# A comparison with and without a summed side output, in the loop over edges of a graph attention layer

## The chip, the cores and the metric

The kernel runs on one core of a Trainium2 chip. The metric is the device time of one execution in microseconds (us). Five engines work side by side, each through its own list of instructions in order: TensorE (PE in the rows, its weight loads PEld), VectorE (DVE), ScalarE (ACT), GpSimd (POOL) and SyncE (SP). They wait for each other through semaphores. Transfers are issued from SP, ACT and POOL and carried by 16 DMA engines.

## The reference, cut to what matters

A layer of graph attention over 12,500 nodes of 128 features and 212,500 edges, sorted by their target node `dst`:

```python
h = relu(layernorm(x))
q = h @ Wq.T + bq;  v = h @ Wv.T + bv           # per node
k = edge_attr_128 @ Wk.T + bk                   # per edge, 8 heads of 16
qs, qd = q[src], q[dst]
in_m, out_m, diag_m = sum(qs * k), sum(qd * k), sum(qs * qd)      # per edge and head
score = (segsoftmax(in_m/4, dst) + segsoftmax(out_m/4, dst) + segsoftmax(diag_m/4, dst)) * edge_weight1**lam
out = x + leaky_relu(segment_sum(score * v[dst], dst) @ Wo.T + bo, 0.1)
```

For every edge two rows of the table of queries are wanted: `q[src]`, which can be any row, and `q[dst]`, which changes slowly, since the edges are sorted by it.

## The kernel before

The kernel has three stages. The node pass (to about 150 us) makes the layer norm, q and v, and writes them to tables in HBM. The edge pass (to about 2230 us) goes over all edges. The output pass fetches the sums of each node and projects them.

The edge pass is a loop of 104 units, each of four groups, so 416 groups; a group is 4 tiles of 128 edges, 512 edges in all. A unit's code is written out by hand for each engine, in an order that puts the work of two or three neighbouring groups between each other (`unit` in each engine's block). In one group:

- GpSimd fetches `q[src]`: `fetch_sources` issues four gathers, one for each tile (line 135, an indirect DMA that reads 128 row numbers from `idx_sb` and fetches as many rows of `q_tab` into `qsrc`). There are 8 buffers of a group each (`RING`), so that a group's gathers may be issued once TensorE has turned the group 8 places earlier (`qs_turned`). TensorE turns the fetched tiles (line 811, `qs_ps`).
- SyncE loads `window`, 128 neighbouring rows of `q_tab` for each tile, in which all targets of the tile lie. To pick each edge's own row, VectorE makes a one-hot mask (`pick_mask`, line 1017): `near_sb` holds for each edge the place of its target in the window, the same on all 128 partitions, and it is compared with `node_col`, the partition's number. TensorE multiplies window and mask (line 802), which gives `q[dst]`, turned, in `qd_ps`.
- TensorE makes the keys (line 791, `k_ps`); ScalarE copies keys and `q[dst]` from PSUM to `kq` (lines 902, 908); VectorE makes the three products (`products`, lines 1027 and 1031), and TensorE sums them over the heads (line 782, `lg_ps`).

Once in a unit VectorE makes the running maximum (`running_max`, lines 1042 to 1053) and the running sums (`running_sums`, lines 1058 and 1063), which ScalarE exponentiates between; once in a unit it also makes two small masks that find the last edge of each node (`make_marks`, line 1103, a comparison of `ramp` with a column, and line 1105, which has two inputs in SBUF). In the unit that comes last, VectorE unpacks these counts (lines 1157 to 1173).

VectorE's order in a group is: products, the mask for the group two places later, then what the unit asks for once. `pick_mask` waits for `near_in` (its table's load) and for `qd_ready`, so that the mask's buffer, one of two, is free. TensorE's `pick` waits for `onehot_ready`, which the mask raises.

Of the kernel before, what the change touches and what calls it, by code (L numbers as in the profile page):

```python
# [17 lines left out]
ALU = mybir.AluOpType  # L18
# [6 lines left out]
P = 128  # L25
# [41 lines left out]
def need(eng, sem, n):  # L67

    if not isinstance(n, int) or n > 0:
        eng.wait_ge(sem, n)  # L70


def gnn_kernel(nc, x, idx, dst_ext, tile_first, ea, dist, wqvT, bqv, wkT, bk, woT, bo, lam,
# [12 lines left out]
    with ExitStack() as ctx:  # L86
# [62 lines left out]

        nodes_done = node_pass(nc, locals())  # L150
        edges_done = edge_pass(nc, locals())
        out_pass(nc, locals())

# [399 lines left out]
def edge_pass(nc, env):  # L553
    ident, wk_sb, bk_col, heads, node_col, nid, ramp, tri, shifts = (env[k] for k in (
        "ident", "wk_sb", "bk_col", "heads", "node_col", "nid", "ramp", "tri", "shifts"))
# [8 lines left out]
    with ExitStack() as ctx:  # L564
        def sb(name, shape, dt=F32):
            return ctx.enter_context(nc.sbuf_tensor(name, shape, dt))
# [4 lines left out]
        sem = env["sem"]  # L571
        ea_sb = sb("ea_sb", [P, QUAD, SUP * P])
        near_sb = sb("near_sb", [P, QUAD, SUP, P], BF16)
        picked = sb("picked", [P, 2])
        pa_sb = sb("pa_sb", [P, QUAD, A + 1, W1])
        window = sb("window", [P, RING, GRP, F])
        onehot = sb("onehot", [P, 2, GRP * P])
# [425 lines left out]
        def _(dve):  # L1003
# [7 lines left out]
            def pick_mask(h, q, m):  # L1011
                n = NG * (QUAD * h + q) + m
                p, g = (q + m // NG) % QUAD, m % NG
                if g == 0:
                    dve.wait_ge(near_in[p], 16 * (h + (q + m // NG) // QUAD + 1))
                need(dve, qd_ready, n - 1)
                nc.vector.tensor_scalar(onehot[:, m % 2, :].rearrange("p (j i) -> p j i", j=GRP),  # L1017
                                        near_sb[:, p, :, :].rearrange("p (j g) i -> p g j i", g=NG)[:, g, :, :],
                                        node_col[:, 0:1], None, ALU.is_equal, ALU.add, accum_out=picked[:, m % 2:m % 2 + 1]
                                        ).then_inc(onehot_ready, 1)  # L1020

            def products(h, q, g):
# [46 lines left out]
            def unit(h, q):  # L1069
                v = scanned(h, q)  # L1070
                p, n = (q - 1) % QUAD, h + (q + QUAD - 1) // QUAD
                for g in range(NG):
                    if is_last(h, q) and g == 2:
                        running_sums(v, p, 1 - q % 2)
                    products(h, q, g)
                    if exists(h, q, g + 2):
                        pick_mask(h, q, g + 2)
                    if g == 0 and v is not None:
                        running_max(v, p, n, 1 - q % 2)
                    if g == 2 and has_marks(h):  # L1080
                        make_marks(h, q)
                    if g == 3 and v is not None and not is_last(h, q):
                        running_sums(v, p, 1 - q % 2)
                    if g == 3 and has_marks(h):
                        take_marks(h, q)
                    if isinstance(h, int) and h == NQUAD - 1:
                        if (q, g) == (0, 1):
                            total_marks()
                        if (q, g) == (0, 3):
                            take_totals()  # L1090
                        if (q, g) == (1, 3):
                            open_words()
                        if (q, g) == (2, 3):
                            count_inside()
# [140 lines left out]
            def place():  # L1235
# [50 lines left out]
                nc.vector.tensor_copy(last_i[:, 1:NN], at).then_inc(edge_step, 1)  # L1286

            pick_mask(0, 0, 0)
            pick_mask(0, 0, 1)
            over_units(unit)  # L1290
            running_max(NCOL - 1, QUAD - 1, NQUAD, 1)
# [275 lines left out]
```

## Time and profile before

| what | value |
|---|---|
| time, median of 3 runs (lowest to highest) | 2386.73 us (2380.41 to 2390.81) |
| time of the profiled execution | 2379.95 us |
| its span, first to last instruction | 2378.1 us |
| busy: PE, DVE, ACT, POOL | 76%, 76%, 39%, 71% |
| granted clock of TensorE, share of full speed | 0.874 |
| data moved | 522.77 MB, 220 GB/s |

The span leaves 1.9 us of the profiled execution's time outside. A share of busy time counts an engine's instructions alone: time that an engine spends between two of them without waiting for anything that the profile shows is called "issue" and is not in it. In the rows, L1017 is line 1017 of the kernel before.

### The profile page before, as it was taken

How to read it: one execution, taken by the hardware profiler on the slowest of the kernel's cores; microseconds unless marked ns; L12 is line 12 of the kernel's file. 1: busy time of each engine (PE TensorE's matmuls, PEld its weight loads, DVE VectorE, ACT ScalarE, POOL GpSimd, SP SyncE). 2: the span in 40 equal slices, each digit the busy share in tenths (PEclk: the TensorE clock that was granted, in tenths of full speed). 3: DMA queues.
4: the chain of work that ended last, by engine and by line, in shares of the span. 5: the costliest groups of instructions: out<-in, count | busy, mean ns of one | idle time of the engine just before them, and what ended most of it. 6: DMA issues, size and time to landing. Idle time of an engine off the chain costs nothing. (4 is left out here: it accounts for less than half of the span.)

```text
span 2378.1 us, 39358 instructions
## 1 busy us (share of the span) xinstructions
PE 1806.5 (76%) x11148; PEld 1121.5 (47%) x11148; DVE 1816.2 (76%) x3163; ACT 922.7 (39%) x1931; POOL 1694.5 (71%) x1775
## 2 busy tenths in 40 slices
PE   3668887878777778778777787787788777778287
PEld 3644544445444444444544544454444444444154
DVE  5559987777777787777778787877777778878556
ACT  4514444434433343444334343443434434343112
POOL 1267777777777777777777777777777777777375
PEclk9879988888999998998889888989889989998667
DMA  5699877777777777777778777777777777774345
GB/s 189 184 306 267 263 229 224 231 223 231 231 225 224 228 230 224 226 227 222 223 218 243 212 232 219 230 229 224 227 229 234 228 224 231 228 224 124 112 146 170
DMA packets 437174, 522.77 MB, mean 220 GB/s; under 512 B 85789, under 2 KB 305313, under 8 KB 436962
## 3 DMA queue, kind: packets, MB, share of 16 engines
q1 hardware_dynamic: 299922, 228.18, 32.3%
q10 hardware_dynamic: 80592, 179.23, 22.9%
q0 software_dynamic: 56448, 112.85, 18.1%
q8 instruction: 94, 1.54, 0.3%
q14 instruction: 118, 0.97, 0.1%
HBM read 435.41 MB, written 84.57 MB: 219 GB/s over the span
## 5 line engine op out<-in xcount | busy, mean ns | idle before, releaser
L135 POOL DMA_INDIRECT qsrc<-q_tab,idx_sb x1664 | 1592.2, 957 | 578.8 <-issue 505.2
L802 PE MATMUL qd_ps<-onehot,window 128*128 128x128 f32 x3328 | 527.5, 310 | 72.6 <-DVE onehot L1017 67.2
L908 ACT COPY kq<-qd_ps 128x512 f32<-128x512 f32 x416 | 243.1, 584 | 862.8 <-PE qd_ps L802 857.8
L811 PE MATMUL qs_ps<-ident,qsrc 128*128 128x128 f32 x1664 | 291.2, 303 | 362.6 <-DMA qsrc<-q_tab,idx_sb 361.7
L802 PEld LDWEIGHTS qd_ps<-onehot,window 128*128 128x128 f32 x3328 | 475.5, 220 | 144.5 <-issue 135.9
L1031 DVE TENSOR_TENSOR prod<-qs_ps,kq 128x1024 f32<-128x1024 f32 x416 | 505.3, 1215 | 24.3 <-PE qs_ps L811 23.1
L791 PE MATMUL k_ps<-ea_sb,wk_sb 128*128 128x512 f32 x832 | 490.8, 675 | 10.0 <-DMA ea_sb<-in_ea 10.0
L1027 DVE SCALAR_TENSOR_TENSOR prod<-k_ps,bk_col,kq 128x512 f32<-128x512 f32 x416 | 309.7, 744 | 205.4 <-PE lg_ps L782 195.7
L811 PEld LDWEIGHTS qs_ps<-ident,qsrc 128*128 128x128 f32 x1664 | 211.2, 156 | 454.1 <-issue 447.2
L902 ACT ACTIVATE kq<-k_ps,bk_col 128x512 f32<-128x512 f32 x416 | 285.9, 687 | 196.5 <-PE k_ps L791 144.9
L782 PE MATMUL lg_ps<-prod,heads 128*32 128x384 f32 x3328 | 360.1, 505 | 0.5 <-DVE prod L1031 0.5
L1017 DVE TENSOR_SCALAR_CACHE_REDUCE onehot<-near_sb,node_col 128x512 f32<-128x512 bf16 x416 | 305.7, 735 | 4.7 <-DMA near_sb<-near_tab 4.7
L843 PEld LDWEIGHTS t_ps<-ident,sums 128*128 128x128 f32 x936 | 116.1, 152 | 221.1 <-issue 214.0
L782 PEld LDWEIGHTS lg_ps<-prod,heads 128*32 128x32 f32 x3328 | 66.2, 109 | 271.8 <-issue 153.8
L1063 DVE TENSOR_TENSOR_SCAN sums<-max_ps,terms 128x387 f32<-128x387 f32 x208 | 189.0, 950 | 3.6
L843 PE MATMUL t_ps<-ident,sums 128*128 128x128 f32 x936 | 177.1, 301 | 6.1 <-DVE sums L1063 4.0
L932 ACT COPY rows<-t_ps 128x384 f32<-128x384 f32 x312 | 148.9, 477 | 81.5 <-PE t_ps L843 71.6
L791 PEld LDWEIGHTS k_ps<-ea_sb,wk_sb 128*128 128x128 f32 x832 | 148.5, 223 | 10.1 <-issue 10.1
L1042 DVE TENSOR_TENSOR_SCAN max_ps<-pa_sb,lg_ps 128x387 f32<-128x387 f32 x104 | 100.2, 964 | 42.5 <-ACT terms L915 41.0
L144 POOL DMA_INDIRECT st<-state,last_i x98 | 92.9, 948 | 31.6 <-issue 31.6
L1114 DVE TENSOR_TENSOR found<-t_ps,found 128x198 f32<-128x198 f32 x100 | 34.9, 349 | 88.1 <-PE t_ps L823 88.1
L1048 DVE TENSOR_TENSOR diffs<-lg_ps,sums 128x384 f32<-128x384 f32 x104 | 58.0, 558 | 57.0 <-ACT sums L920 57.0
(170 smaller groups left out, 1170.0 us busy)
## 6 DMA issues: line engine op xcount, KB each, us to landing
ea_sb<-in_ea ACTq DMA_DIRECT2D x416, 256.0 KB, 3.7
window<-q_tab SPq DMA_DIRECT2D x1664, 64.0 KB
state<-rows ACTq DMA_DIRECT2D x104, 576.0 KB
near_sb<-near_tab SPq DMA_DIRECT2D x104, 512.0 KB
pa_sb<-pa_tab SPq DMA_DIRECT2D x104, 258.0 KB
qsrc<-q_tab,idx_sb POOLq DMA_INDIRECT x1664
xs<-in_x SPq DMA_DIRECT2D x15, 448.0 KB, 5.7
q_tab<-qs SPq DMA_DIRECT2D x14, 448.0 KB, 2.5
```

The lines of the kernel that those rows point to most:

```text
L135: pool.indirect_dma_start(out=qsrc[:, r, j, :], out_offset=None, in_=q_tab, in_offset=bass.IndirectOffsetOnAxis(ap=idx_sb[:, q, g * GRP + ...
L782: t = nc.tensor.matmul(lg_ps[2 * SUP * j:2 * SUP * (j + 1), :, 1:W1], heads[:, g, :], prod[:, m % 2, :, j * P:(j + 1) * P], start=g == 0, ...
L791: nc.tensor.matmul(k_ps[:, m % 2, :], wk_sb[:, :], ea_sb[:, p, g * GRP * P:(g + 1) * GRP * P], start=True, stop=True).then_inc(k_ready, 1)
L802: t = nc.tensor.matmul(qd_ps[:, at], window[:, r, j, :], onehot[:, m % 2, at], start=True, stop=True)
L811: t = nc.tensor.transpose(qs_ps[:, m % 2, j * P:(j + 1) * P], qsrc[:, r, j, :], ident[:, :])
L843: t = nc.tensor.transpose(t_ps[:, a * P:(a + 1) * P], sums[:, b, k, a, 1:W1], ident[:, :])
L902: nc.scalar.activation(kq[:, m % 2, 0, :], k_ps[:, m % 2, :], ACT.Identity, bias=bk_col[:, 0:1]).then_inc(k_copied, 1)
L908: nc.scalar.copy(kq[:, m % 2, 1, :], qd_ps[:, :]).then_inc(qd_copied, 1)
L1017: nc.vector.tensor_scalar(onehot[:, m % 2, :].rearrange("p (j i) -> p j i", j=GRP), near_sb[:, p, :, :].rearrange("p (j g) i -> p g j i", ...
L1027: nc.vector.scalar_tensor_tensor(out=prod[:, g % 2, 2, :], in0=k_ps[:, g % 2, :], scalar=bk_col[:, 0:1], in1=kq[:, g % 2, 1, :], op0=ALU.a ...
L1031: nc.vector.tensor_tensor(prod[:, g % 2, 0:2, :], qs_ps[:, g % 2, :].unsqueeze(1).to_broadcast([P, 2, GRP * P]), kq[:, g % 2, :, :], ALU.m ...
L1063: s = nc.vector.tensor_tensor_scan(sums[:, b, k, :, :].rearrange("p a i -> p (a i)"), max_ps[:, :, :].rearrange("p a i -> p (a i)"), terms ...
```

## The change

The comparison of line 1017 loses its second operation (`ALU.add`) and with it the column `accum_out`, into which it summed its result over the free dimension. Nobody reads the column, so its tile `picked` goes too. The mask in `onehot` keeps its values, and every instruction its place in the order; lines behind the removed one move up by one. In the build of before, the summing form is two instructions on VectorE (a comparison, and one that writes the sum); the plain form is one.

```diff
@@ -571,7 +571,6 @@
         sem = env["sem"]
         ea_sb = sb("ea_sb", [P, QUAD, SUP * P])
         near_sb = sb("near_sb", [P, QUAD, SUP, P], BF16)
-        picked = sb("picked", [P, 2])
         pa_sb = sb("pa_sb", [P, QUAD, A + 1, W1])
         window = sb("window", [P, RING, GRP, F])
         onehot = sb("onehot", [P, 2, GRP * P])
@@ -1016,7 +1015,7 @@
                 need(dve, qd_ready, n - 1)
                 nc.vector.tensor_scalar(onehot[:, m % 2, :].rearrange("p (j i) -> p j i", j=GRP),
                                         near_sb[:, p, :, :].rearrange("p (j g) i -> p g j i", g=NG)[:, g, :, :],
-                                        node_col[:, 0:1], None, ALU.is_equal, ALU.add, accum_out=picked[:, m % 2:m % 2 + 1]
+                                        node_col[:, 0:1], None, ALU.is_equal
                                         ).then_inc(onehot_ready, 1)
```

## Rows read from the trace of the kernel before

**Rows 1.** The page: busy time of the engines, and POOL in 40 slices.
```profile
PE 1806.5 (76%) x11148; PEld 1121.5 (47%) x11148; DVE 1816.2 (76%) x3163; ACT 922.7 (39%) x1931; POOL 1694.5 (71%) x1775
POOL 1267777777777777777777777777777777777375
```
**Rows 2.** Groups by line, POOL: busy us, mean ns | idle before, ended by.
```profile
L135 POOL DMA_INDIRECT qsrc<-q_tab,idx_sb x1664 | 1592.2, 957 | 578.8 <-issue 505.2 <-DMA q_tab<-qs 61.5 <-PE qs_ps L811 11.5
```
**Rows 3.** Line 135 alone: ns min/median/max, first and last start.
```profile
L135 POOL DMA_INDIRECT qsrc<-q_tab,idx_sb x1664: 940/945/3822, 99.0 to 2207.6; - x185
```
**Rows 4.** Order of time, POOL: start us, us, what [idle before <-releaser].
```profile
1002.37 0.94 POOL L135 DMA_INDIRECT qsrc<-q_tab,idx_sb  x1 [0.30 <-PE qs_ps L811]
1003.62 0.95 POOL L135 DMA_INDIRECT qsrc<-q_tab,idx_sb  x1 [0.30 <-issue]
```
**Rows 5.** Waits of the whole trace: us in total, times, longest.
```profile
PE qs_ps L811 <- DMA qsrc<-q_tab,idx_sb: 361.7, 142, 5.7
...
PE qd_ps L802 <- DVE onehot L1017: 67.2, 47, 5.9
...
POOL qsrc L135 <- PE qs_ps L811: 11.5, 36, 0.8
```
**Rows 6.** Groups by line and form, DVE.
```profile
L1017 DVE TENSOR_SCALAR_CACHE_REDUCE onehot<-near_sb,node_col 128x512 f32<-128x512 bf16 x416 | 305.7, 735 | 4.7 <-DMA near_sb<-near_tab 4.7
...
L1058 DVE TENSOR_TENSOR terms<-terms,pa_sb 128x384 f32<-128x384 f32 x104 | 58.8, 565 | 1.0 <-ACT max_ps L925 1.0
...
L531 DVE TENSOR_TENSOR pa<-dist_sb,keep 128x1664 f32<-128x1664 f32 x1 | 1.9, 1881 | 0.0
...
L439 DVE TENSOR_SCALAR keep<-dist_sb,lam 128x1664 f32<-128x1664 f32 x1 | 1.1, 1086 | 0.0
L442 DVE TENSOR_SCALAR dist_sb<-dist_sb 128x1664 f32<-128x1664 f32 x1 | 1.0, 1027 | 0.0
```
**Rows 7.** Line 1103 alone: ns min/median/max, first and last start.
```profile
L1103 DVE TENSOR_SCALAR at_row<-ramp,mark_row x104: 276/282/510, 162.1 to 2127.9; 128x128 bf16<-128x128 f32 x104
```
**Rows 8.** Order of time, near 1504 us.
```profile
1503.94 0.74 DVE L1017 TENSOR_SCALAR_CACHE_REDUCE onehot<-near_sb,node_col 128x512 f32<-128x512 bf16 x1
1504.61 0.08 DVE L1017 DVE_READ_ACCUMULATOR onehot<-near_sb,node_col 128x1 f32 x1
1504.61 0.28 DVE L1103 TENSOR_SCALAR at_row<-ramp,mark_row 128x128 bf16<-128x128 f32 x1
1504.81 0.62 DVE L1105 SCALAR_TENSOR_TENSOR under<-ramp,mark_col,delta 128x396 bf16<-128x396 f32 x1
1504.89 1.36 POOL L135 DMA_INDIRECT qsrc<-q_tab,idx_sb  x1 [0.30 <-issue]
```
**Rows 9.** Order of time, near 1587 us.
```profile
1586.78 0.28 DVE L1103 TENSOR_SCALAR at_row<-ramp,mark_row 128x128 bf16<-128x128 f32 x1
1586.88 0.99 POOL L135 DMA_INDIRECT qsrc<-q_tab,idx_sb  x1 [0.30 <-issue]
```
**Rows 10.** Order of time, near 1524 us.
```profile
1523.94 0.34 DVE L1103 TENSOR_SCALAR at_row<-ramp,mark_row 128x128 bf16<-128x128 f32 x1
1524.03 0.94 POOL L135 DMA_INDIRECT qsrc<-q_tab,idx_sb  x1 [0.30 <-issue]
```
**Rows 11.** Order of time, near 1081 us.
```profile
1080.90 0.74 DVE L1017 TENSOR_SCALAR_CACHE_REDUCE onehot<-near_sb,node_col 128x512 f32<-128x512 bf16 x1
1081.08 0.95 POOL L135 DMA_INDIRECT qsrc<-q_tab,idx_sb  x1 [0.30 <-issue]
...
1081.56 0.51 DVE L1103 TENSOR_SCALAR at_row<-ramp,mark_row 128x128 bf16<-128x128 f32 x1
```
**Rows 12.** Order of time, in the last unit.
```profile
2174.49 1.90 POOL L135 DMA_INDIRECT qsrc<-q_tab,idx_sb  x1 [0.30 <-issue]
2175.29 0.98 DVE L1161 TENSOR_SCALAR bits<-bits 128x1584 int32<-128x1584 int32 x1
...
2176.70 3.82 POOL L135 DMA_INDIRECT qsrc<-q_tab,idx_sb  x1 [0.30 <-issue]
```

## The prediction

> **What bounds the kernel now.** I read the page first. PE and DVE are the busiest at 76%, POOL has 71% [rows 1], and nothing there names a bound. POOL's slices do: an unbroken row of sevens through the whole edge pass, the mark of an engine that never has to wait. The groups by line settle it. POOL's 1664 gathers hold it for 1592.2 us, and of the 578.8 us idle before them 505.2 are "issue", time in which it waited for nothing; 61.5 are the wait for the table of q before the first one, and only 11.5 are put down to TensorE's turning [rows 2]. The order of time shows what "issue" is: a gather of 0.94 us, a gap of 0.30 us, the next, 1.25 us behind, and where the gap is put down to TensorE (at 1002.37) it is the same 0.30 [rows 4]. So those 11.5 us, over 36 gaps with one of 0.8 us among them [rows 5], are hardly waits either. 1664 gathers at 1.25 us are 2080 us; they run from 99.0 to 2207.6 + 0.94 = 2208.5, 2109.5 us [rows 3]. All but some 30 us of the edge pass is POOL putting out gathers back to back, and the others follow: TensorE waits 361.7 us for gathered rows, while it waits 67.2 us for masks [rows 5]. The edge pass ends when POOL's row of gathers ends, and what comes behind it has no mask left in it.
>
> The rest of the 30 us matters here. The median gather takes 945 ns, the longest 3822 [rows 3], the mean 957 [rows 2]: 1592.2 - 1664 x 0.945 = 19.7 us of stretched gathers. At 1504.89 one takes 1.36 us [rows 8]. Something lengthens gathers without a semaphore, and it is VectorE.
>
> **The change, part by part.**
>
> *VectorE's own time.* Today the mask takes 735 ns, and the next instruction starts 0.67 us after it (1503.94 to 1504.61); the accumulator's write of 0.08 us starts with that next one and adds nothing [rows 8]. The plain form shows twice over 1664 elements, at 1027 ns and, with its number from a column as the mask has it, at 1086; over 128 elements, line 1103, from f32 to bf16 and with a column, it has a median of 282 [rows 6, 7]. The last two give (1086 - 282) / 1536 = 0.523 ns an element and 215 ns fixed. The two-input form takes (1881 - 565) / 1280 = 1.03 ns an element [rows 6]. So the plain form runs at twice the rate, and neither mixed types nor the column stop it. The mask: 512 x 0.523 + 215 = 483 ns; I take 486, as its fixed part is known to some ns only. It goes from 735 to 486 ns: 249 ns x 416 = 104 us off VectorE. On the end of the kernel this is worth 0: POOL's gathers cover it, none waits for VectorE, and even the 67.2 us that TensorE waits for masks lies beside them. If that cover were gone, up to 67 us could be had. Behind the last gather no mask starts, so nothing is gained there either (at most one mask's 0.25 us ahead of it).
>
> *What the new form does to POOL.* Line 1103 is a plain comparison that already runs beside the gathers once a unit, and its rows show the two at the same door, in both directions:
>
> - A gather that starts while it runs is late. At 1586.88 the gather takes 0.99, line 1103 having ended at 1587.06 [rows 9]: it ends 0.81 us behind the comparison's end, and so does the one of 1.36 us behind line 1105's end at 1505.43 (0.82) [rows 8], an operation with two inputs in SBUF. A gather so needs something at 0.945 - 0.815 = 0.13 us after its start, and gets it only when the VectorE operation ends.
> - At 1523.94 line 1103 starts 0.09 us ahead of the gather; there the gather keeps its 0.94 and VectorE is late (0.34) [rows 10]. So 0.10 us ahead is about the point where the comparison wins.
> - At 1081.56, 0.48 us into a gather, line 1103 takes 0.51 instead of 0.28 [rows 11]: the gather holds the door then, and VectorE waits. That costs nothing here.
> - At 2175.29 a plain operation of 0.98 us was there first. It ends at 2176.27 and the gather, of 1.90 us, at 2176.39, 0.12 us behind it [rows 12].
>
> The Trainium skill, SBUF — State Buffer, section "Who interferes with whom", names the door: a port pair that VectorE and GpSimd share as an exclusive lock, which a `tensor_scalar` can take by its two-port mode, but "not the form that also writes out its accumulator". The trace agrees: at 1080.90 the summing form of line 1017 starts 0.18 us ahead of a gather and runs 0.56 us into it, and the gather takes its usual 0.95 [rows 11].
>
> So the change puts 416 operations that hold the door where 104 short comparisons [rows 7] and the two-input operations of lines 1105 and 1058, one of each a unit, do now. The price of one: it delays the next gather if it starts between 0.486 - 0.13 = 0.36 and 0.10 us ahead of that gather, a window of 0.26 in 1.25 us, by 0 to 0.26, mean 0.13 us. If masks start at any point of the 1.25 us alike, that is 0.21 x 0.13 x 416 = 11.4 us. Later in a gather, between 0.34 and 0.48 us after its start, a mask ends up to 0.97 us in and the gather 0.12 us behind that, so up to 0.14 us late, mean 0.07: 0.14 / 1.25 x 0.07 x 416 = 3.3 us. Together 14.7 us, all on the path, since POOL has no slack.
>
> The bounds. Below: if all masks fell clear of the windows the cost is 0; and since the marks' operations follow the mask in the third group, their own stretches can shrink or grow. Of the 19.7 us, 2.9 + 1.0 us belong to the two gathers of rows 12, which no mask touches; if half of the other 16 went, that would be -8 us. Above: the last bullet's 0.12 us is one row; if a gather held back there must redo the rest of its 0.945 from about 0.70 us, masks that start from 0.21 to 0.48 us in cost 0 to 0.27 us, 0.216 x 0.135 x 416 = 12 us in place of 3.3, 23 us in all. If masks kept step with the gathers inside the first window, each could cost 0.13: 54 us. I take 15 us, the evenly spread one with the row's own value, since two units show masks that start 0.95 and 0.18 us ahead of a gather [rows 8, 11], no fixed step, and this is nearest to the rows.
>
> *The tile `picked`.* 8 bytes a partition go, and what lies behind moves by as much. Cost 0: if it changed a transfer, the gathers' period would still cover it.
>
> Sum: the profiled execution 2379.95 + 15 = 2395 us. The median of the runs lies 6.8 us above that execution, so the forecast for the median is 2386.7 + 15 = 2401.7, say 2402 us, 0.6% up. About 0.5% (12 us) is what a measurement of this kernel can tell from no change.
>
> **The rivals.**
>
> 1. *Hidden anyway, 2387 us.* Either the plain form over four strided bf16 rows does not run at two elements a cycle and never takes the door, or the masks fall where gathers don't mind. For the first speaks that none of the rows reads bf16; against it, line 1103 writes it. For the second: after a wait for gathered rows, VectorE's mask comes at a fixed delay to a gather, and one waiting VectorE more often keeps step more often. Its own range is -8 to +8 us.
> 2. *Faster, 2374 us.* The place is the third group of a unit, where lines 1103 and 1105 follow the mask, and the fourth, with line 1058, all holders of the door. If the shorter mask moves these out of the windows, the gathers lose most of their stretches, up to some 13 us, while the masks themselves fall clear. It decides if stretches saved exceed stretches added; 208 operations against 416 speak against it.
> 3. *The lock is wholesale, 2421 us.* If a gather cannot start at all while a mask runs, and a mask that starts in the 0.30 us gap holds it back to the mask's end, 0.24 x 416 = 101 masks delay a gather by 0.19 to 0.49 us, mean 0.34: 34 us. Rows 10 and 11 speak against it, since a gather and a comparison overlap for most of their time. The Trainium skill, same section, has the pair held "for the whole instruction", which would be this case; the sum goes by the rows.
>
> That the gain of VectorE shows up after all (TensorE's 67 us) would need POOL to have waited, and its gaps say no.
>
> **How the numbers follow.** The forecast's mechanism 0.58, with an own range of 2392 to 2414; rival 1 0.24, rival 2 0.05, rival 3 0.13. Above 2398.7 (slower by over 0.5%) lie about seven tenths of the forecast's case, 0.41, and rival 3 with 0.13: 0.54. Faster by over 0.5% is most of rival 2 and a little of rival 1: 0.05. The rest, 0.41, is within 0.5%. The range takes in the forecast's case, the upper part of rival 1 and the lower of rival 3: 2385 to 2422.
>
> **What would show it.** Line 1016's mask at about 0.49 us with no accumulator instruction, some at 0.7 us where a gather holds the door. VectorE's busy time down by about 100 us. The gathers' median still 945 ns and their gap 0.30, but their mean up from 957 to about 966, with 90 to 140 gathers stretched by 0.05 to 0.3 us and ending 0.81 us behind a mask's end. The last gather starts at about 2222 in place of 2207.6, and the time behind it is unchanged. Wrong would be: a mask at 0.73 us (rival 1, first form), a mean gather still at 957 (rival 1, second form), a mean under 950 (rival 2), or gathers stretched to the end of every mask that meets them (rival 3).

## The result and the profile after

The changed kernel takes 2409.64 us (median, 2406.41 to 2417.78), the kernel before 2387.37 us (2380.41 to 2390.81) in the runs made beside it: a ratio of 1.010, with a 95% interval of 1.0086 to 1.0115, or 22 us more. Forecast were 2402 us, in a range of 2385 to 2422.

Which part of the page moved? Busy time by engine, and POOL's slices, after:

```profile
PE 1804.7 (75%) x11148; PEld 1128.8 (47%) x11148; DVE 1718.9 (71%) x2747; ACT 923.1 (38%) x1931; POOL 1718.5 (71%) x1775
POOL 1267777777777777777777777777777777777375
```

Against [rows 1], VectorE has 97 us less to do, and 416 instructions fewer; POOL has 24.0 us more to do with the same number of instructions. The groups of both by line (columns as in rows 2), and then each line alone (as in rows 3):

```profile
L135 POOL DMA_INDIRECT qsrc<-q_tab,idx_sb x1664 | 1616.2, 971 | 582.0 <-issue 510.0 <-DMA q_tab<-qs 62.8 <-PE qs_ps L810 8.8
...
L1016 DVE TENSOR_SCALAR onehot<-near_sb,node_col 128x512 f32<-128x512 bf16 x416 | 208.2, 501 | 5.0 <-DMA near_sb<-near_tab 5.0
```
```profile
L135 POOL DMA_INDIRECT qsrc<-q_tab,idx_sb x1664: 940/945/3817, 100.4 to 2234.8; - x185
...
L1016 DVE TENSOR_SCALAR onehot<-near_sb,node_col x416: 467/477/715, 145.9 to 2232.5; 128x512 f32<-128x512 bf16 x139
```

The mask fell from a mean of 735 to one of 501 ns, with a median of 477. A gather still takes 945 ns at the median, but its mean rose from 957 to 971 ns [rows 2, 3]: the whole of POOL's 24.0 us is gathers that were stretched. The span grew by 28.5 us, from 2378.1 to 2406.6. The first gather starts 1.4 us later, the stretch from first to last gather start grew from 2108.6 to 2134.4 us (25.8: the 24.0, and 1.8 in gaps), and what comes behind is 1.3 us longer. These profiled executions lie 28.8 us apart (2379.95 and 2408.79) and the medians 22.3, since the one of before was a short one. The last gather starts at 2234.8, where the prediction had about 2222.

Two stretches of the timeline after show the two kinds that the prediction counted (start, duration, what):

```profile
185.53 0.48 DVE L1016 TENSOR_SCALAR onehot<-near_sb,node_col 128x512 f32<-128x512 bf16 x1
185.72 1.10 POOL L135 DMA_INDIRECT qsrc<-q_tab,idx_sb  x1 [0.30 <-issue]
...
211.20 1.01 POOL L135 DMA_INDIRECT qsrc<-q_tab,idx_sb  x1 [0.30 <-issue]
211.62 0.48 DVE L1016 TENSOR_SCALAR onehot<-near_sb,node_col 128x512 f32<-128x512 bf16 x1
```

At 185.53 a mask starts 0.19 us ahead of a gather and ends at 186.01; the gather ends at 186.82, 0.81 behind it. At 211.62 a mask starts 0.42 us into a gather and ends at 212.10; the gather ends at 212.21, 0.12 behind it once rounding is allowed for. These two distances, 0.82 and 0.12 us, mark who held a gather back. In each trace, all 1664 gathers were gone through and each stretch was put down to the VectorE operation whose end lies 0.82 us ("early") or 0.12 us ("late") ahead of the gather's end, within 0.01 us. The table has the sums in us, each as time beyond 0.945 us a gather, in some places with the number of gathers in brackets. "Mask" is the comparison in whatever form the run has it, "product" and "marks" are its neighbours on VectorE. The column "rest" is the starting phase, the count unpacking of the last unit, and what fits nobody.

| kernel | mask, early | mask, late | product (line 1058 before) | marks (line 1105 before) | rest | all |
|---|---|---|---|---|---|---|
| before | 0 | 0 | 4.2 | 10.2 | 5.3 | 19.7 |
| after | 14.1 (101) | 4.1 (53) | 13.7 (36) | 4.3 (29) | 7.5 | 43.7 |
| mask in four short pieces | 5.3 | 0 | 9.8 | 8.3 | 7.7 | 31.1 |
| mask with two inputs | 28.3 (111) | 0 | 14.4 | 7.0 | 6.8 | 56.5 |
| plain in every other group | 6.4 | 1.0 | 4.6 | 4.4 | 5.9 | 22.3 |
| summing, others short | 0 | 0 | 1.2 | 0.4 | 5.3 | 6.9 |
| plain, product short | 13.0 | 3.7 | 6.5 | 4.0 | 9.1 | 36.3 |
| plain, others short | 7.3 | 6.5 | 35.0 | 0.6 | 11.5 | 60.9 |
| the same with spacer | 15.2 | 6.2 | 0.4 | 0.4 | 8.4 | 30.6 |
| plain with spacer | 11.8 | 3.1 | 0.9 | 3.8 | 5.1 | 24.7 |
| plain, tile kept | 13.0 | 3.2 | 13.2 | 3.3 | 7.7 | 40.4 |

The last column goes with the time: in each of the ten runs, its rise over 19.7 us and the median's distance from the kernel before (24.0 and 22.3 us for the change) differ by less than 5 us.

So 18.2 us of the change's 24.0 are the masks themselves. The other 6 are a shift among the operations around them: the product, which has two inputs in SBUF, rose from 4.2 to 13.7, the marks fell from 10.2 to 4.3, and the rest rose by 2.2. The product's rise is not in the prediction. The trace shows how it comes about:

```profile
1280.67 0.95 POOL L135 DMA_INDIRECT qsrc<-q_tab,idx_sb  x1 [0.30 <-issue]
1281.26 0.60 DVE L1016 TENSOR_SCALAR onehot<-near_sb,node_col 128x512 f32<-128x512 bf16 x1
1281.79 0.54 DVE L1057 TENSOR_TENSOR terms<-terms,pa_sb 128x384 f32<-128x384 f32 x1
1281.92 1.23 POOL L135 DMA_INDIRECT qsrc<-q_tab,idx_sb  x1 [0.30 <-issue]
...
217.47 0.48 DVE L1016 TENSOR_SCALAR onehot<-near_sb,node_col 128x512 f32<-128x512 bf16 x1
217.58 1.65 POOL L135 DMA_INDIRECT qsrc<-q_tab,idx_sb  x1 [0.30 <-issue]
217.86 0.55 DVE L1057 TENSOR_TENSOR terms<-terms,pa_sb 128x384 f32<-128x384 f32 x1
```

At 1281.26 the mask comes 0.59 us into a gather that holds the door, is held up (0.60) and ends 1.19 us after that gather's start. Masks that came between about 0.5 and 0.71 us into a gather and were held up ended at this same place, however early they came. A product behind such a mask so starts 0.13 us ahead of the next gather and holds it back by 0.28. This pattern stands 25 times in the trace. At 217.47 mask and product hold one gather back in turn, for 0.70 us: the product takes the door from the mask's hands while the gather waits. This stands 9 times. Together they are 7 + 6 of the 13.7 us. The table gives a stretch to the operation that ended last; in these nine the mask ends 0.36 us into the gather and would alone have cost 0.23, so some 2 us of the product's 13.7 are the mask's own.

### The profile page after: what moved, and what is told of

Same layout as the page of the kernel before. It is cut to its first block and busy times, and to the rows that moved or that the text cites. A ratio compares the mean times of both kernels' runs of the same rounds, so it can differ in the third digit from the quotient of the medians.

```text
span 2406.6 us, 38942 instructions
## 1 busy us (share of the span) xinstructions
PE 1804.7 (75%) x11148; PEld 1128.8 (47%) x11148; DVE 1718.9 (71%) x2747; ACT 923.1 (38%) x1931; POOL 1718.5 (71%) x1775
## 5 line engine op out<-in xcount | busy, mean ns | idle before, releaser
L135 POOL DMA_INDIRECT qsrc<-q_tab,idx_sb x1664 | 1616.2, 971 | 582.0 <-issue 510.0
L810 PE MATMUL qs_ps<-ident,qsrc 128*128 128x128 f32 x1664 | 296.6, 308 | 403.5 <-DMA qsrc<-q_tab,idx_sb 402.2
L1016 DVE TENSOR_SCALAR onehot<-near_sb,node_col 128x512 f32<-128x512 bf16 x416 | 208.2, 501 | 5.0 <-DMA near_sb<-near_tab 5.0
```

What stands on the lines that cost most here:

```text
L135: pool.indirect_dma_start(out=qsrc[:, r, j, :], out_offset=None, in_=q_tab, in_offset=bass.IndirectOffsetOnAxis(ap=idx_sb[:, q, g * GRP + ...
L810: t = nc.tensor.transpose(qs_ps[:, m % 2, j * P:(j + 1) * P], qsrc[:, r, j, :], ident[:, :])
```

## The experiments

Times are medians, with the ratio to the kernel before run beside them; that one's medians were 2386.3 us beside the first four, 2385.2 us beside the plain mask with one or both neighbours cut short and the two with half the gathers, and 2389.6 us beside the two with a spacer and the one with the tile kept. So experiments of different sets are better compared by their distance from these.

### The mask in four short pieces

```diff
-                nc.vector.tensor_scalar(onehot[:, m % 2, :].rearrange("p (j i) -> p j i", j=GRP),
-                                        near_sb[:, p, :, :].rearrange("p (j g) i -> p g j i", g=NG)[:, g, :, :],
-                                        node_col[:, 0:1], None, ALU.is_equal
-                                        ).then_inc(onehot_ready, 1)
+                for j in range(GRP):
+                    s = nc.vector.tensor_scalar(onehot[:, m % 2, j * P:(j + 1) * P], near_sb[:, p, j * NG + g, :],
+                                                node_col[:, 0:1], None, ALU.is_equal)
+                s.then_inc(onehot_ready, 1)
```

> The plain mask in four comparisons of one tile (128 columns) each, instead of one of 512; same result. Door theory (a gather is held back only by a VectorE operation that took the shared door before the gather's 0.13 us and ends after it): each short one takes about 0.28 us and can hold a gather back only if it starts 0.15 to 0.10 us ahead of it, 0.05/1.25 x 0.025 us x 1664 = 2 us in all, and none of the late kind; the mask's stretches (18 us in the changed kernel) nearly vanish, time near the kernel before, 2387 to 2395 us. Rival (the plain form holds gathers back in proportion to the time that it runs): four of 0.28 us run longer than one of 0.48, so at least the +22 us of the changed kernel, 2410 us or more. Rival (a shorter VectorE timetable moves other operations into the gathers' way): the mask's slot is now longer than before, so no more than 2387 us or any small shift.

Measured: 2401.0 us, ratio 1.005 (1.0036 to 1.0070). The masks' own stretches fell from 18.2 to 5.3 us, none of them of the late kind, though VectorE spends 371.0 us on masks in place of 208.2:

```profile
L1017 DVE TENSOR_SCALAR onehot<-near_sb,node_col 128x128 f32<-128x128 bf16 x1664 | 371.0, 302 | 4.9 <-DMA near_sb<-near_tab 4.9
```

The rival that goes by time is out: VectorE's time on masks rose and their stretches fell. What counts is how long a single operation holds on. The time itself came out above the expected 2387 to 2395. Product and marks together stretch gathers by 18.1 us here (14.4 before), the short pieces by 5 and not 2, and the rest by 2.4 us more; that is 11.4 of the 14.7 us. The part of the neighbours is a shift of the timetable, as the second rival had it, but not from a shorter slot, as the masks' slot is longer here.

### The mask as a comparison of two inputs

```diff
-                nc.vector.tensor_scalar(onehot[:, m % 2, :].rearrange("p (j i) -> p j i", j=GRP),
+                nc.vector.tensor_tensor(onehot[:, m % 2, :].rearrange("p (j i) -> p j i", j=GRP),
                                         near_sb[:, p, :, :].rearrange("p (j g) i -> p g j i", g=NG)[:, g, :, :],
-                                        node_col[:, 0:1], None, ALU.is_equal
+                                        node_col[:, 0:1].unsqueeze(2).to_broadcast([P, GRP, P]), ALU.is_equal
```

> The mask as a comparison of two tensors in SBUF, the second being the node column repeated, at one element a cycle (about 0.69 us). Door theory: it holds only a gather's early need (at 0.13 us), as lines 1105 and 1058 do; starts from 0.56 to 0.02 us ahead of a gather hold it back by 0.27 us on average: 0.54/1.25 x 0.27 x 416 = 48 us, so about 2430 us (2420 to 2445), with gathers that end 0.82 us behind a mask's end and none 0.12 us behind. Rival (only the two-elements-a-cycle form disturbs gathers): as the kernel before, 2387 us.

Measured: 2423.4 us, ratio 1.016 (1.0141 to 1.0178). The expected range was 2420 to 2445. This form takes 683 ns where the plain one takes 477 and is still the worst for the gathers so far, so it is not the plain form's speed that disturbs them. The group, and a place in order of time:

```profile
L1016 DVE TENSOR_TENSOR onehot<-near_sb,node_col 128x512 f32<-128x512 bf16 x416 | 284.2, 683 | 5.3 <-DMA near_sb<-near_tab 5.3
```
```profile
157.97 0.68 DVE L1016 TENSOR_TENSOR onehot<-near_sb,node_col 128x512 f32<-128x512 bf16 x1
158.33 1.15 POOL L135 DMA_INDIRECT qsrc<-q_tab,idx_sb  x1 [0.31 <-issue]
```

The mask ends at 158.65 and the gather at 159.48, 0.83 behind. 111 gathers were held back early and none late, as expected; their sum, 28.3 us, is less than the 48 of evenly spread starts.

### The plain form in every other group

```diff
+                more = (ALU.add,) if m % 2 else ()
                 nc.vector.tensor_scalar(onehot[:, m % 2, :].rearrange("p (j i) -> p j i", j=GRP),
                                         near_sb[:, p, :, :].rearrange("p (j g) i -> p g j i", g=NG)[:, g, :, :],
-                                        node_col[:, 0:1], None, ALU.is_equal, ALU.add, accum_out=picked[:, m % 2:m % 2 + 1]
+                                        node_col[:, 0:1], None, ALU.is_equal, *more,
+                                        **({"accum_out": picked[:, 0:1]} if more else {})
```

> The plain form in every other group, the summing form in the rest (before and after mixed half and half). Door theory: half of the masks' 18 us of stretches, 9 us, plus or minus some us from lines 1105 and 1058 that follow: 2393 to 2402 us. Rival (the loss comes from a shift of the timetable as a whole, in or out): either end, 2387 or 2410 us.

Measured: 2389.4 us, ratio 1.0014 (1.0005 to 1.0024), under the expected 2393 to 2402. The 208 plain masks cost 7.4 us, a little under half of 18.2. But the marks gave back 5.8 of it (10.2 to 4.4), and the product stayed at 4.6 where the changed kernel has 13.7. The trace shows which mask stands ahead of each: the marks follow a plain mask in 100 of 104 units and a summing one in none, as in the changed kernel, and there they have 4.3; the product follows a summing mask in 103 units and a plain one in none, as in the kernel before, and there it has 4.2. So what a neighbour costs goes with the form of the mask straight ahead of it, and not with the number of plain masks, and it can be of either sign.

### The summing mask kept, the other two cut short

```diff
-                    nc.vector.scalar_tensor_tensor(out=under[:, c, :, :],
-                                                   in0=ramp[:, 0:NN].unsqueeze(1).to_broadcast([P, NQ, NN]),
-                                                   scalar=mark_col[:, m], in1=delta[:, :, m].to_broadcast([P, NQ, NN]),
-                                                   op0=ALU.is_gt, op1=ALU.mult).then_inc(marks_made, 1)
+                    for k in range(NQ):
+                        s = nc.vector.tensor_scalar(under[:, c, k, :], ramp[:, 0:NN], mark_col[:, m],
+                                                    delta[:, k, m], ALU.is_gt, ALU.mult)
+                    s.then_inc(marks_made, 1)
...
-                nc.vector.tensor_tensor(terms[:, 1, :, 1:W1], terms[:, 0, :, 1:W1],
-                                        pa_sb[:, p, A, 1:W1].unsqueeze(1).to_broadcast([P, A, P]), ALU.mult
-                                        ).then_inc(weighted_ready, 1)
+                for a in range(A):
+                    s = nc.vector.tensor_tensor(terms[:, 1, a, 1:W1], terms[:, 0, a, 1:W1],
+                                                pa_sb[:, p, A, 1:W1], ALU.mult)
+                s.then_inc(weighted_ready, 1)
```

> The kernel before with its summing mask kept, and the two other holders of the door cut short: line 1105 becomes four plain comparisons of 99 columns (about 0.28 us each), line 1058 three products of 128 columns (0.28 us each) in place of one of 384. Door theory: in the trace before, gathers held back by line 1105 lose 10.2 us and by line 1058 4.2 us; short pieces leave about 2 to 3 us of that, so 11 us faster than before: 2376 us (2372 to 2380), with the mean gather at about 0.95 us. Rival (stretches of gathers are made up elsewhere, not on the path): 2387 us.

Measured: 2377.1 us, ratio 0.9962 (0.9948 to 0.9975): 9 us faster than the kernel before, and 33 faster than the changed one, while these two lines now take more of VectorE's time:

```profile
L1107 DVE TENSOR_SCALAR under<-ramp,mark_col,delta 128x99 bf16<-128x99 f32 x416 | 113.1, 349 | 0.0
L1059 DVE TENSOR_TENSOR terms<-terms,pa_sb 128x128 f32<-128x128 f32 x312 | 72.5, 288 | 1.4 <-ACT max_ps L925 1.4
...
L135 POOL DMA_INDIRECT qsrc<-q_tab,idx_sb x1664 | 1579.4, 949 | 582.5 <-issue 508.7 <-DMA q_tab<-qs 60.9 <-PE qs_ps L811 12.6
```

186 us where it was 124 [rows 6 for the product; the marks were 104 times 0.62, as in rows 8], and the gathers' busy time is down by 12.8 us, from 1592.2 to 1579.4, with 9 between the medians. Stretches of gathers are on the path.

### The plain mask, the product cut short

The edit is the second half of the one above, on the changed kernel.

> The changed kernel (plain mask) with line 1057's product of 384 columns as three of 128. In the changed kernel's trace, gathers held back by that product lose 13.7 us (before: 4.2), mostly where a gather held the mask up first: the mask then ends 1.19 us after that gather's start and the product begins 0.135 us ahead of the next gather. Theory of the chain (a held-up mask hands VectorE over at a fixed place, and the product behind it, 0.54 us long, holds the next gather back by 0.28 us): a product of 0.29 us that begins there ends at 0.15 us and costs 0.02, so about 11 us of the 13.7 go: 2398 us (2394 to 2402). Rival (the product's stretches grew by chance of the timetable and go elsewhere when it is changed): 2405 to 2412 us.

Measured: 2399.9 us, ratio 1.0057 (1.0043 to 1.0071), 10 us less than the changed kernel (8 when each is taken against the kernel before beside it). The repeated pattern of 0.28 us is gone, and of the product's 13.7 us 6.5 are left; 5.0 of these are six gathers held back through the mask and all three products at 0.83 us each.

### The plain mask, both cut short

The edit of the fourth experiment on the changed kernel.

> The changed kernel (plain mask) with line 1057 in three products and line 1104 in four plain comparisons, as in the run of the kernel before with both cut short (2377 us). The two differ in the mask's form alone, so this isolates the masks' own stretches, 18 us in the changed kernel's trace: 2377 + 18 = 2395 us (2391 to 2400). Rival (the plain mask harms only through the operations behind it): 2377 to 2383 us.

Measured: 2421.9 us, ratio 1.0146 (1.0123 to 1.0168). A miss of over 20 us, and slower than the changed kernel. The trace names the place:

```profile
697.40 0.47 DVE L1016 TENSOR_SCALAR onehot<-near_sb,node_col 128x512 f32<-128x512 bf16 x1
697.67 1.63 POOL L135 DMA_INDIRECT qsrc<-q_tab,idx_sb  x1 [0.30 <-issue]
697.79 0.68 DVE L1058 TENSOR_TENSOR terms<-terms,pa_sb 128x128 f32<-128x128 f32 x3
```

The three products end at 698.47 and the gather at 699.30, 0.83 behind the last. It waited through the mask and through all three: short pieces help only if the gather gets in between, and here each took the door from the one before it. 37 gathers were held back so, by 0.76 us on average (28 us), and 13 more through the three products alone (7 us). The profiled execution took 2431.8 us, 10 more than the median, so the trace's sums are on the high side.

### The same with a spacer

A small summing comparison is put ahead of the three products; the tile `idle` that it writes is new, and its line is left out here.

```diff
+                nc.vector.tensor_scalar(idle[:, 0:16], ident[:, 0:16], node_col[:, 0:1], None, ALU.is_equal, ALU.add,
+                                        accum_out=idle[:, 32:33])
                 dve.wait_ge(exps_ready, v + 1)
```

> The run with the plain mask and both others cut short (2422 us), with one small summing comparison of 16 columns (about 0.2 us, a form that does not take the door) between the mask and the three products. In that run's trace the gathers lose 35 us behind 'mask, then three products back to back': 37 units where a gather already held back by the mask is held back through all three products as well, and 13 through the three products. Theory of the handed-on door (the next VectorE operation takes the door from the ending one while the gather waits, when it is ready at once): the spacer leaves the gather a gap, so at least 30 of the 35 us go; the masks' own 14 to 18 us stay: 2388 to 2397 us. Rival (three short operations hold gathers back whatever stands ahead of them): 2415 us or more.

Measured: 2397.1 us, ratio 1.0040 (1.0024 to 1.0056). The added instructions, and what they did to the gathers:

```profile
L1057 DVE TENSOR_SCALAR_CACHE_REDUCE idle<-ident,node_col 128x16 f32<-128x16 f32 x104 | 23.2, 223 | 0.0
...
L135 POOL DMA_INDIRECT qsrc<-q_tab,idx_sb x1664 | 1603.0, 963 | 582.6 <-issue 508.5 <-DMA q_tab<-qs 60.7 <-PE qs_ps L811 13.4
```

More work on VectorE made the kernel 25 us faster. The product's 35.0 us became 0.4. What is left against the fourth experiment is the mask's form (and the spacer): 15.2 + 6.2 = 21.4 us of masks in the trace, 20 us between the medians (2397.1 and 2377.1), 17 when each is taken against the kernel before beside it.

### The changed kernel with the spacer

> The changed kernel (2410 us) with the same small summing comparison between the mask and line 1057's product, nothing cut short. Theory: the 9 units in which mask and product hold one gather back for 0.70 us lose the product's 0.47 of it (4 us), and the 25 in which a mask held up by a gather hands over 0.135 us ahead of the next gather, so that the product holds that back by 0.28, start the product 0.07 us into the gather instead, which is then served first (7 us): about 2399 us (2395 to 2403). Rival (the product's losses are unconnected with the mask): 2407 to 2413 us.

Measured: 2398.0 us, ratio 1.0032 (1.0018 to 1.0046). The product's stretches went from 13.7 to 0.9 us, 14.9 of the masks' 18.2 stayed. Both patterns behind the mask were what the theory said, as far as a spacer can tell: it moves the product and leaves the masks.

### Half the gathers, with either mask

These two kernels leave out two of a group's four gathers and turn each fetched tile twice. The same edit is made on the kernel before and on the changed one.

```diff
-            for j in range(GRP):
+            for j in range(GRP // 2):
                 r = (NG * q + g) % RING
                 pool.indirect_dma_start(out=qsrc[:, r, j, :], out_offset=None, in_=q_tab,
...
-                pe.wait_ge(q_in[r], 16 * GRP * (2 * h + w + 1))
+                pe.wait_ge(q_in[r], 16 * (GRP // 2) * (2 * h + w + 1))
                 for j in range(GRP):
-                    t = nc.tensor.transpose(qs_ps[:, m % 2, j * P:(j + 1) * P], qsrc[:, r, j, :], ident[:, :])
+                    t = nc.tensor.transpose(qs_ps[:, m % 2, j * P:(j + 1) * P], qsrc[:, r, j // 2, :], ident[:, :])
```

> The kernel before with two gathers a group in place of four (832 instead of 1664); the turned source rows repeat, so the part of the result that comes from q[src] is left wrong. POOL then needs 832 x 1.25 = 1040 us and is no bound. Theory (POOL's gathers bound the kernel): far faster than 2387, 1950 to 2150 us, bound by PE and VectorE. Rival (PE or VectorE bound it already): over 2300 us. It is the reference for the next run.

> The changed kernel with two gathers a group in place of four, the source rows repeated as in the run before it. With POOL's cover gone, the theory has VectorE's 104 us partly come through and the held-back gathers cost nothing: faster than the same kernel with the summing mask by 10 to 100 us. Rival (the plain mask slows something other than POOL's gathers, such as TensorE or the loads): slower than it, by up to 22 us.

Measured: 2105.7 us with the summing mask (ratio 0.882, 0.8797 to 0.8842) and 1950.6 us with the plain one (0.816, 0.8142 to 0.8186). Halving POOL's work takes 280 us off, so POOL was the bound. With it gone the plain mask is worth 155 us. VectorE's slices are full, and POOL now waits for TensorE. Each mask has its row of the page and its row of the waits, summing first:

```profile
DVE  5649999999999899999999999998999999998366
```
```profile
POOL qsrc L135 <- PE qs_ps L811: 550.2, 201, 5.8
```
```profile
DVE  4556999999999999999999999999999999997366
```
```profile
POOL qsrc L135 <- PE qs_ps L810: 352.2, 171, 6.6
```

155 is more than the 103 us that VectorE's busy time fell by (1808.5 to 1705.6) and beyond the expected 10 to 100. TensorE's matmuls were busy 100 us less too (1718.1 to 1617.9) with the same instructions, at a mean granted clock of 0.951 in place of 0.915 of full speed, and TensorE's waits for masks fell from 243.8 to 182.7 us. How the 155 divide among these was not tested. The rival, slower by up to 22 us, is out.

### The tile kept

> The changed kernel with the unread tile of 8 bytes a partition kept, so that every later tile stands where it stood before. Theory (the form of the mask is all): as the changed kernel, 2405 to 2414 us. Rival (the tiles' new places cost something): nearer to 2387 us.

Measured: 2407.9 us, ratio 1.0082 (1.0062 to 1.0101), as the changed kernel. Where the tiles lie is not the cause.

## Why the prediction was right, and where it fell short

*What bounds the kernel.* Right. 1664 gathers back to back set the end, and VectorE's 97 us less were worth nothing. Half the gathers made the kernel 280 us faster, and only then did the shorter mask pay. The prediction's aside that without this cover up to 67 us could be had was too low: it paid 155.

*The mask's new duration.* 486 ns were taken, and the median is 477; masks held up by a gather reach 715, where about 0.7 us was said. The time taken from line 1103's fixed part was right to 10 ns, with bf16 read in place of f32.

*The door.* Right in both directions and in both distances: 101 gathers end 0.82 us behind a mask and 53 end 0.12 us behind one. By its windows, masks spread evenly would have met 87 and 47. Its sum of 11.4 us early and 3.3 late became 14.1 and 4.1. Even spread was a guess, and it came out near for both. Of gathers stretched by 0.05 to 0.3 us the prediction had 90 to 140, and the trace has 185, where there were 46 before.

*The neighbours.* This is the term that was mis-sized. The prediction said that the marks' own stretches can shrink or grow, gave a bound for shrinking alone (8 us), and took 0; the product it named only as a holder of the door and in rival 2. They and the rest went up by 5.8 us: product +9.5, marks -5.9, rest +2.2. The mean of a gather so rose to 971 and not to about 966. What the working missed is that a mask held up by a gather is released at a fixed point of that gather, so that what follows no longer falls anywhere in the 1.25 us: a product behind such a mask began 0.13 us ahead of the next gather each time. The half-plain kernel bears it out: behind summing masks, which a gather does not hold up, the product stayed at 4.6 us. The rows held it: line 1103 held up [rows 11] ends 0.99 us in, and a mask with 0.2 us more to do would then end at 1.19, where it does.

*The sum.* Forecast +15, measured +22: 18 from the masks (15 taken) and some 6 from the neighbours (0 taken) make 24 in the profiled execution. The range of 2385 to 2422 took in parts of two rivals and was wide enough for both misses.

*The rivals.* Hidden anyway: out, by 22 us. Faster: out, though the marks did lose 5.9 us as that rival said; the product gained more. The wholesale lock (34 us): out. A gather that starts 0.19 us behind a mask's start ends 0.81 us behind the mask's end, where a gather put off as a whole would end 0.945 behind it; gathers that start up to 0.07 us behind a mask's start keep their 0.94 us, where that rival had them wait for the mask's whole duration; and the masks' sum is 18 us. The Trainium skill, SBUF — State Buffer, section "Who interferes with whom", has the second comer "fully" blocked for the first's whole instruction. For the mask as the holder the trace agrees in part: what the gather needs at 0.13 us waits to the mask's end. For the gather as the holder it does not agree, as a mask that starts 0.42 us into one runs in its usual 0.48. The Trainium skill, same section, also has a VectorE instruction with two SBUF inputs contend with a GpSimd instruction that reads SBUF. The two-input mask agrees: 111 gathers held back by it, all of them early.

*Left open.* When a waiting gather is passed over by the next VectorE operation. In the changed kernel it happened in 9 units, with masks that start about 0.12 us ahead of a gather and the product straight behind them, while other masks with the same start, three of them with the product behind, let the gather in. With both others cut short it happened for starts between 0.31 and 0.06 us ahead, 37 times. The spacer shows that a gap cures it; why the gap is sometimes there without one was not found.

## What to carry to other kernels

What follows rests on this one kernel. Where GpSimd's gathers are the bound, count what VectorE does to them before counting what it saves: a form that is faster for VectorE can take what the gathers need, and VectorE's saved time lies off the path. The price was set by how far a single operation reached beyond 0.13 us of a gather and by what started straight behind it. So a slower form (the summing mask), short pieces (the mask in four, the product in three), or a small operation of a harmless form in between each made a kernel here faster; short pieces straight behind another holder made one slower. A side output that nobody reads may be what keeps the form harmless. The harm shows in the durations of the other engine's instructions, and in no wait.

## What the runs showed of the hardware

- A plain comparison with its number from a column takes 467 to 480 ns over 512 elements, bf16 to f32, where the summing form takes 735; the summing form never stretched a gather (0 of 1664, 416 masks).
- A gather of 0.945 us needs the door at two times: what VectorE holds 0.13 us into it moves its end to 0.82 us behind VectorE's, and a plain comparison that runs late in it (started 0.37 to 0.52 us in) moves its end to 0.12 us behind. The two-input form did the first (111 times) and never the second.
- A plain mask that comes between about 0.52 and 0.71 us into a gather ends 1.19 us after the gather's start, whenever it came; between 0.48 and 0.52 it goes either way.
- Three two-input operations in a row can keep the door from a waiting gather throughout (1.63 us for a gather of 0.945), and one small operation between them and the mask ended that: 35.0 us of stretches became 0.4.
